# Narrower score tiles, a three-product form of two convolutions, and two vector operations on GpSimd

### Which function is being tuned?

```python
# tokenizer; x: [128, 128, 64, 3], convolutions 5 x 3 (pad 2, 1), 5 x 2, 5 x 2 over (64, width), channels are the 128 tokens
h = layernorm(x.reshape(b, t, j * 3), ln0_g, ln0_b).reshape(b, t, j, 3)
h = relu(conv2d(h, conv1_w, conv1_b, ((2, 2), (1, 1))))
h = layernorm(h.reshape(b, t, j * 3), ln0_g, ln0_b).reshape(b, t, j, 3)
h = relu(conv2d(h, conv2_w, conv2_b, ((2, 2), (0, 0))))
h = layernorm(h.reshape(b, t, j * 2), ln1_g, ln1_b).reshape(b, t, j, 2)
h = relu(conv2d(h, conv3_w, conv3_b, ((2, 2), (0, 0))))
...
res = layernorm(res, ln1_g, ln1_b)
return res @ out_w + out_b
# attention, 8 heads of 8
scores = einsum('bhqd,bhkd->bhqk', q, k) / sqrt(dk)
p_ = softmax(where(mask, scores, -1e+32), axis=-1) * mask
distcum = cumsum(p_, axis=-1)
disttotal = p_.sum(-1, keepdims=True)
dist = sqrt(clip((disttotal - distcum) * pos, 0.0))
total_effect = clip(exp(dist * gamma), 1e-05, 100000.0)
scores = where(mask, scores * total_effect, -1e+32)
p = softmax(scores, axis=-1)
```

### What was edited?

- Scores: key copies of 4 heads instead of 8, each score product on 32 rows of queries and keys (4 heads) instead of 64, 256 columns instead of 512, in the order of `tiles`.
- First two convolutions: a three-product form. GpSimd subtracts the middle input column from its neighbours (`cd1`, `cd2`), TensorE multiplies the differences by single taps and the middle column by the sum of two taps (`w1s`, `w2s`), ScalarE copies that shared product out of PSUM (`rc1`, `rc2`), and VectorE adds it to two output columns in PSUM (`sum1`, `sum2`).
- The subtraction of the second maximum (`x2`) and the norm of the result (`normed3`) move from VectorE to GpSimd.
- Most steps run one turn earlier, and the order of the work on every engine is new; statistics buffers are doubled.

The diff's core:

```diff
+    w1s, w2s = sb("w1s", [128, 5, 128]), sb("w2s", [128, 5, 128])
...
+    cd1, cd2 = sb("cd1", [128, 2, 2, 2, J + 4]), sb("cd2", [128, 2, 2, 2, J + 4])
+    rc1, rc2 = sb("rc1", [128, 2, 2, J]), sb("rc2", [128, 2, 2, J])
...
+    KT = sb("KT", [128, 4, T])
+    hm = sb("hm", [128, 4])
...
+    c1 = psum[:, 5].rearrange("p (w g j) -> p w g j", w=4, g=2)
+    c2 = psum[:, 6, 0:384].rearrange("p (w g j) -> p w g j", w=3, g=2)
...
+    tiles = [(0, 0, 0, S0, 0, True), (1, 1, 0, S2, 0, True), (0, 1, 0, S1, 0, True), (1, 1, 2, S2, 256, False), (0, 1, 2, S1, 256, False), (1, 0, 0, S0, 256, False)]
...
+                w1v, w2v = w1[:].rearrange("p (h w) o -> p h w o", w=3), w2[:].rearrange("p (h w) o -> p h w o", w=2)
+                link(dve.tensor_tensor(w1s[:], w1v[:, :, 1], w1v[:, :, 2], ALU.add))
+                link(dve.tensor_tensor(w2s[:], w2v[:, :, 0], w2v[:, :, 1], ALU.add))
...
+            normed3_n = counter(pool, "normed3_n")
 
             def body(t, par, live):
-                if live(4):
-                    after(pool, s["dist1"], t - 3)
-                    after(pool, s["recip1"], t - 3)
-                    for k, (e, n) in enumerate(zip(parts(Dd[:, (par - 4) % 2]), (HALF, T))):
-                        i = pool.tensor_tensor(e, e, spread(rT[:, (par - 4) % 2, 8 * k:8 * k + 8], n), ALU.mult)
+                if live(1):
+                    after(pool, s["normed1"], t)
+                    after(pool, s["conv2"], t - 2)
+                    pool.tensor_tensor(cd2[:, (par - 1) % 2], cin2[:, (par - 1) % 2, 0:3:2], cin2[:, (par - 1) % 2, 1].unsqueeze(1).to_broadcast([128, 2, 2, J + 4]), ALU.subtract).then_inc(s["cd2"], 1)
+                if live(5):
+                    after(pool, s["max2"], t - 4)
+                    for k, (e, n) in enumerate(zip(parts(Dd[:, (par - 5) % 2]), (HALF, T))):
+                        i = pool.tensor_tensor(e, e, spread(mx[:, (par - 5) % 2, 1, 8 * k:8 * k + 8], n), ALU.subtract)
+                    i.then_inc(s["x2"], 1)
+                if live(0):
+                    after(pool, s["normed0"], t + 1)
+                    after(pool, s["conv1"], t - 1)
+                    pool.tensor_tensor(cd1[:, par % 2], cin1[:, par % 2, 0:3:2], cin1[:, par % 2, 1].unsqueeze(1).to_broadcast([128, 2, 2, J + 4]), ALU.subtract).then_inc(s["cd1"], 1)
+                if live(1):
+                    after(pool, s["res_turned"], t - 2)
+                    counted(pool, normed3_n, ready, s["var3"], s["rstd3"])
+                    for g in range(2):
+                        i = pool.tensor_scalar(resn[:, (par - 1) % 2, g], y3[:, (par - 1) % 2, g].rearrange("p h j -> p (h j)"), mv[:, 3, (par - 1) % 2, g, 0:1], rstd[:, 3, (par - 1) % 2, g:g + 1],
+                                              ALU.subtract, ALU.mult)
+                    i.then_inc(s["normed3"], 1)
+                if live(2):
+                    after(pool, s["h_tok"], t - 1)
+                    pool.tensor_tensor(h_all[:, bass.ds(t - 2, 1)].rearrange("p u s d -> p (u s) d"), hcur[:, (par - 2) % 2], unit[:], ALU.mult).then_inc(s["h_kept"], 1)
+                if live(3):
+                    after(pool, s["dist1"], t - 2)
+                    after(pool, s["recip1"], t - 2)
+                    for k, (e, n) in enumerate(zip(parts(Dd[:, (par - 3) % 2]), (HALF, T))):
+                        i = pool.tensor_tensor(e, e, spread(rT[:, (par - 3) % 2, 8 * k:8 * k + 8], n), ALU.mult)
                     i.then_inc(s["d_ready"], 1)
-                if live(4):
-                    after(pool, s["h_tok"], t - 3)
-                    pool.tensor_tensor(h_all[:, bass.ds(t - 4, 1)].rearrange("p u s d -> p (u s) d"), hcur[:, (par - 4) % 2], unit[:], ALU.mult).then_inc(s["h_kept"], 1)
-            each_pair(pool, 4, body, 4, 12)
+            each_pair(pool, 5, body, 4, 12)
...
+                    after(dve, s["rc2"], t)
+                    dve.tensor_tensor(c2[:, 0:2], c2[:, 0:2], rc2[:, (par - 1) % 2].unsqueeze(1).to_broadcast([128, 2, 2, J]), ALU.add).then_inc(s["sum2"], 1)
...
+                    after(dve, s["rc1"], t + 1)
+                    dve.tensor_tensor(c1[:, 0:2], c1[:, 0:2], rc1[:, par % 2].unsqueeze(1).to_broadcast([128, 2, 2, J]), ALU.add).then_inc(s["sum1"], 1)
...
-                    after(dve, s["max2"], t - 4)
-                    for k, (e, n) in enumerate(zip(parts(Dd[:, (par - 5) % 2]), (HALF, T))):
-                        i = dve.tensor_tensor(e, e, spread(mx[:, (par - 5) % 2, 1, 8 * k:8 * k + 8], n), ALU.subtract)
-                    i.then_inc(s["x2"], 1)
...
-                    after(dve, s["var3"], t - 1)
-                    after(dve, s["rstd3"], t - 1)
-                    after(dve, s["res_turned"], t - 3)
-                    for g in range(2):
-                        i = dve.tensor_scalar(resn[:, (par - 2) % 2, g], y3[:, (par - 2) % 2, g].rearrange("p h j -> p (h j)"), mv[:, 3, (par - 2) % 2, g, 0:1], rstd[:, 3, (par - 2) % 2, g:g + 1],
-                                              ALU.subtract, ALU.mult)
-                    i.then_inc(s["normed3"], 1)
...
+                    after(act, s["conv2"], t)
+                    after(act, s["sum2"], t - 2)
+                    act.activation(rc2[:, (par - 1) % 2], c2[:, 2], ACT.Copy).then_inc(s["rc2"], 1)
...
+                    after(act, s["conv1"], t + 1)
+                    after(act, s["sum1"], t - 1)
+                    act.activation(rc1[:, par % 2], c1[:, 3], ACT.Copy).then_inc(s["rc1"], 1)
...
+                    for h in range(4):
                         i = act.activation(KT[:, h], S0[:, 0:T], ACT.Copy, scale=hm[:, h:h + 1])
                     i.then_inc(s["KT"], 1)
...
+                    after(pe, s["normed1"], t)
+                    after(pe, s["act2"], t - 1)
+                    for kh in range(5):
+                        i = pe.matmul(c2[:, 2], w2s[:, kh], cin2[:, (par - 1) % 2, 1, :, kh:kh + J], start=kh == 0, stop=kh == 4, skip_group_check=True)
...
+                    after(pe, s["cd2"], t)
+                    for kh in range(5):
+                        for w in range(2):
+                            i = pe.matmul(c2[:, w], w2[:, kh * 2 + w], cd2[:, (par - 1) % 2, w, :, kh:kh + J], start=False, stop=kh == 4, skip_group_check=True)
+                    i.then_inc(s["conv2"], 1)
...
+                    after(pe, s["normed0"], t + 1)
+                    freed(pe, t, (s["h_tok"], 2), (s["resT"], 2), (s["act1"], 1))
+                    for kh in range(5):
+                        pe.matmul(c1[:, 1:3], w1[:, kh * 3], cin1[:, par % 2, 0:2, :, kh:kh + J], start=kh == 0, stop=False, skip_group_check=True)
+                        i = pe.matmul(c1[:, 2], w1[:, kh * 3 + 1], cin1[:, par % 2, 2, :, kh:kh + J], start=False, stop=False, skip_group_check=True)
...
+                    after(pe, s["cd1"], t + 1)
+                    for kh in range(5):
+                        pe.matmul(c1[:, 3], w1s[:, kh], cin1[:, par % 2, 1, :, kh:kh + J], start=False, stop=kh == 4, skip_group_check=True)
+                        pe.matmul(c1[:, 0], w1[:, kh * 3 + 1], cd1[:, par % 2, 0, :, kh:kh + J], start=False, stop=kh == 4, skip_group_check=True)
+                        i = pe.matmul(c1[:, 1], w1[:, kh * 3 + 2], cd1[:, par % 2, 1, :, kh:kh + J], start=False, stop=kh == 4, skip_group_check=True)
+                    i.then_inc(s["conv1"], 1)
...
-                    for bank, k, h0, n in ((S0, 0, 0, HALF), (S1, 1, 0, T), (S2, 1, 4, T)):
+                    for n, (rows, k, h0, bank, at, first) in enumerate(tiles):
+                        keys, heads = (T, 2) if k else (HALF, 4)
+                        if n == 5:
+                            after(pe, s["s_low"], t - 1)
                         for g in range(2):
-                            r = slice(64 * g, 64 * g + 64)
-                            pe.matmul(bank[r], QT[r, HALF * k:HALF * k + HALF], KT[r, h0:h0 + 512 // n, 0:n], start=True, stop=False, skip_group_check=True)
+                            r = slice(64 * g + 32 * rows, 64 * g + 32 * rows + 32)
+                            i = pe.matmul(bank[64 * g:64 * g + 64, at:at + 256], QT[r, HALF * k:HALF * k + HALF], KT[r, h0:h0 + heads, 0:keys], start=first, stop=False, skip_group_check=True)
...
-                        i = pe.matmul(c1[:, 1:3], w1[:, kh * 3 + 0], cin1[:, (par - 1) % 2, 0:2, :, kh:kh + J],
-                                      start=False, stop=False)
...
-                        i = pe.matmul(c1[:, 0:2], w1[:, kh * 3 + 2], cin1[:, (par - 1) % 2, 1:3, :, kh:kh + J],
-                                      start=False, stop=kh == 4)
...
-                        i = pe.matmul(c1, w1[:, kh * 3 + 1], cin1[:, par % 2, 0:3, :, kh:kh + J],
-                                      start=kh == 0, stop=False)
...
-                        i = pe.matmul(c2, w2[:, kh * 2 + 0], cin2[:, (par - 1) % 2, 0:2, :, kh:kh + J], start=kh == 0, stop=False)
...
```

(93 more changed lines are left out.)

554 lines of the change are left out of this document (247 added, 307 removed).

### What did one profiled run look like?

The page is one execution under the profiler, slowest core; times in us unless marked ns, Lnnn a source line. Parts: engine busy times, 40 slices in busy tenths (PEclk is TensorE's granted clock), DMA queues, the critical chain, the costliest instruction groups (busy, mean ns, idle before and its releaser), DMA issues. The chain is left out here.

```text
span 3099.1 us, 69268 instructions
## 1 busy us (share of the span) xinstructions
PE 2917.6 (94%) x23056; PEld 2343.6 (76%) x23120; DVE 2531.7 (82%) x7846; ACT 1875.5 (61%) x4485; POOL 739.4 (24%) x1372
## 2 busy tenths in 40 slices
PE   5999999999999999999999997579999999999998
PEld 3778778778778778787787785468877778787786
DVE  3799899999999899999999987248877777777784
ACT  1565656655656656566566655257767776776674
POOL 0011011110110110110110111135544445454442
PEclk9999999999999999999999996569999999999998
DMA  2000000000000000000000000100000000000000
GB/s 85 9 9 7 9 9 6 9 9 6 9 9 6 9 8 7 9 7 9 9 7 9 9 1 1 37 1 10 15 14 14 13 12 13 13 13 11 13 14 17
DMA packets 51739, 36.83 MB, mean 12 GB/s; under 512 B 23574, under 2 KB 50456, under 8 KB 51352
## 3 DMA queue, kind: packets, MB, share of 16 engines
q1 hardware_dynamic: 51480, 33.40, 4.1%
HBM read 29.18 MB, written 4.19 MB: 11 GB/s over the span
## 5 line engine op out<-in xcount | busy, mean ns | idle before, releaser
L351 POOL TENSOR_TENSOR ta_Dd<-ta_Dd,ta_rT 128x512 f32<-128x512 f32 (+1 forms) x128 | 187.5, 1483 | 1711.1 <-DVE ta_Dd L463 1711.1
L808 PE MATMUL psum<-ta_cin,ta_w 128*128 128x384 f32 x640 | 223.7, 495 | 14.6 <-DVE ta_cin L513 10.5
L636 ACT ACTIVATE ta_KT<-psum,ta_hm 128x128 f32<-128x128 f32 x512 | 138.9, 382 | 145.9 <-PE psum L755 145.9
L405 DVE TENSOR_TENSOR_SCAN ta_R<-ta_cont,ta_E 128x1536 f32<-128x1536 f32 x64 | 214.9, 3357 | 0.6 <-ACT ta_E L585 0.6
L665 ACT ACTIVATE ta_Ss<-psum 128x1536 f32<-128x1536 f32 x64 | 92.8, 1450 | 185.7 <-PE psum L802 185.7
L808 PEld LDWEIGHTS psum<-ta_cin,ta_w 128*128 128x128 f32 x640 | 116.4, 190 | 98.1 <-DVE ta_cin L513 26.4
L799 PE MATMUL psum<-ta_KT,ta_QT 64*64 64x512 f32 x768 | 182.6, 609 | 0.8 <-ACT ta_QT L654 0.8
L402 DVE SCALAR_TENSOR_TENSOR ta_Dd<-ta_Dd,ta_Ss 128x1536 f32<-128x1536 f32 x64 | 112.5, 1758 | 75.4 <-ACT ta_Dd L577 75.4
L750 PE MATMUL psum<-ta_cin,ta_w 128*128 128x256 f32 x640 | 165.9, 410 | 3.6 <-DVE ta_cin L443 3.6
L727 PE MATMUL psum<-ta_cin,ta_w 128*128 128x128 f32 x1280 | 159.8, 279 | 0.0
L710 PE MATMUL psum<-ta_cin,ta_w 128*128 128x128 f32 x1280 | 155.6, 276 | 0.0
(11 more groups left out here) (291 smaller groups left out, 8165.9 us busy)
## 6 DMA issues: line engine op xcount, KB each, us to landing
ta_xin<-in_x_dram SPq DMA_DIRECT2D x64, 192.0 KB, 2.4
ly_wsel<-in_r_wr_dram SPq DMA_DIRECT2D x64, 129.0 KB, 2.1
out_dram<-ly_fin SPq DMA_DIRECT2D x128, 32.0 KB, 2.0
ta_w<-in_w_dram SPq DMA_DIRECT2D x1, 1280.0 KB
ta_w<-in_w_dram SPq DMA_DIRECT2D x1, 960.0 KB
ta_posg<-in_c_pos_dram SPq DMA_DIRECT2D x1, 768.0 KB
ta_cont<-in_c_cont_dram SPq DMA_DIRECT2D x1, 768.0 KB
ta_w<-in_w_dram SPq DMA_DIRECT2D x1, 640.0 KB
```

The source lines that it names most:

```text
L351: i = pool.tensor_tensor(e, e, spread(rT[:, (par - 4) % 2, 8 * k:8 * k + 8], n), ALU.mult)
L405: dve.tensor_tensor_scan(R[:, 0:SA][:, ::-1], cont[:, ::-1], E1[:, ::-1], 0.0, ALU.mult, ALU.add).then_inc(s["scanned"], 1)
L808: i = pe.matmul(c1, w1[:, kh * 3 + 1], cin1[:, par % 2, 0:3, :, kh:kh + J], start=kh == 0, stop=False)
```

### How long did it take before?

| | |
|---|---|
| median of 3 runs | 3093.07 us (3090.16 to 3095.26) |
| the profiled execution | 3100.97 us |
| its span | 3099.1 us |
| busy over the span | PE 2917.6 (94%), DVE 2531.7 (82%), ACT 1875.5 (61%), POOL 739.4 (24%) |
| 600 to 1200 us, inside the first stage | PE 593.19, PEld 469.76, DVE 546.50, ACT 363.25, POOL 69.19 us busy of 600; granted clock 0.99 |
| 2400 to 3000 us, inside the second stage | PE 574.69, DVE 473.88, ACT 426.02, POOL 300.60 us busy of 600 |

### What was predicted before the run?

TensorE bounds before, VectorE after: 24.2 us of work, 2 of stalls and 0.6 of gaps and waits make some 26.8 us a pair; 2.2 us saved times 64 pairs takes 141 us off, giving 2952 us, range 2860 to 3050.

### Did it help?

Change in run time: +2.2%.

The kernel became slower: 3158.57 us (3152.66 to 3172.62) against 3094.16 us (3090.16 to 3096.77), a ratio of 1.0216 with an interval of 1.018 to 1.0252. The prediction said 2952 us, faster. The profiled execution took 3152.66 us, its span was 3150.8 us.

A forecast was written before the change was run, and what follows sets the result against it.

The forecast's parts named there:

- by columns in the convolutions: First stage, TensorE: first convolution from 8.2 to 7.15 us a pair, second from 4.7 to 3.6, priced by matmul columns.
- four-way score tiles: First stage, TensorE: twelve 256-column score products on 32 rows, four at once, estimated to save 1.4 of 2.8 us a pair.
- 0.6 us of gaps: First stage: 0.6 us a pair added to VectorE's work for gaps and waits.
- 2 of stops: First stage: 2 us a pair added back for VectorE operations that stand still while GpSimd works.
- The two PSUM sums: First stage, VectorE: two added PSUM sums of 256 elements, estimated at about 0.45 us each.
- forecast at 8.5 us a pair: First stage: GpSimd's work estimated to go from 3.4 to about 8.5 us a pair.
- VectorE now the bound: First stage: VectorE, with stalls, gaps and waits, bounds a pair at some 26.8 us; TensorE falls to some 25.1.
- The rival to slower: First stage: GpSimd's added 5 us stop VectorE one for one, chain opens waits; 29.7 us a pair, 3138 us; slower 0.12.
- the new chain: First-stage convolution: GpSimd, TensorE, ScalarE, VectorE, ScalarE in sequence, said in the slower case to open waits.

### Why was the prediction wrong?

The prediction was 2952 us, 141 us faster; measured were 3158.57 us, 64 us slower than before (ratio 1.0216).

**The main cause: TensorE's work shrank, and its clock took the gain back.** The prediction had TensorE fall from 28.6 to 25.1 us a pair, by columns in the convolutions and by four-way score tiles. The work did shrink so: at full clock, in a pair of a run with five added products and the two moved operations back on VectorE, TensorE's own work was 25.25 us and the scores took 1.52 us instead of 2.79. The step that failed is that all of it was priced at the full clock that the kernel before had. After the change some 6.7 us of every pair ran at half the clock (granted 0.50, though in the pair looked at TensorE was busy in all of it), where the scores took 2.83 us and the output projection 1.12 instead of 0.56. Busy time was 28.3 us a pair against 28.8 before: by that one pair, some 3.0 of some 3.5 us saved were lost. Running 6.7 us at half clock accounts for up to half of that stretch, 3.35 us.

That the clock costs this time was shown from the other side. With the two operations back on VectorE, the first stage ended at 2117.6 us at a clock of 0.86. Adding 2.65 us of useless products to each pair raised the clock to 0.98 and brought the end forward to 2082.8. The products also filled 1.7 us a pair in which TensorE had waited for the result's norm, but that alone would have left 31.2 us of TensorE work in a pair that took 30.17. With the same products added to the kernel after, and nothing else, TensorE's busy time rose by 0.6 us a pair and not by 2.65, at a clock of 0.99: some 2 us were given back there.

**Why slower, and not only unchanged: new waits of TensorE.** The prediction allowed 0.6 us of gaps. TensorE's idle time grew from 0.33 to 1.60 us a pair: in the 1500 us from 300 to 1800 us, 36.5 us of waits for the result's norm on GpSimd, 20.3 at turns of the loop, where before there were 5.8, and 15.3 of issue ahead of the masks (8.1 before). So 0.5 us less busy and 1.27 more idle make 0.76 us a pair, and 29.92 us against 29.16. The norm's two operations of 128 elements took 3.06 us on GpSimd in the pair looked at, against 1.32 on VectorE before. GpSimd is not that much slower: one takes 0.79 us alone, but the first began in every pair beside VectorE's 1.71-us product of 1536 elements and ended 0.84 or 1.16 us behind it. Nor does the move alone make the wait: with both operations back on VectorE, the norm behind that same product, TensorE waited 81.4 us for it. What the wait goes with is the norm's place behind that product; moving it elsewhere was not tried.

**VectorE did not get lighter.** The prediction summed it from 26.4 to 24.2 us plus 2 of stops; its busy time went from 26.6 to 27.4. The two PSUM sums were sized well (0.83 us against 0.9). The stops were not: three normalization steps took 6.0 us a pair instead of 2.35, so some 3.7 of stops; where one began behind GpSimd's 3-us multiplication or subtraction, it ended with it. One relief was left out: the 16-element product that stood still before fell from 1.33 to 0.175 us. GpSimd itself was forecast at 8.5 us a pair and had 10.9. Here the mechanism was named and its price was too low.

**"VectorE now the bound" was wrong for this kernel.** With GpSimd's subtraction left out but for 4 columns of each head, and VectorE's sum of the attention output moved a turn later, VectorE's busy time fell from 1372 to 1313 us of 1500 and it waited 99.9 us for TensorE; the kernel was only 10 us faster than after, hardly clear of the noise, and TensorE was still busy 28.35 us a pair at a clock of 0.87. With the subtraction alone so cut the median was 23 us lower, so the stops did cost something, though far less than the loss. VectorE's limit is near, though: with the clock back at 0.99 by the same added products, but VectorE left as the change has it, the kernel took 3218.7 us, and VectorE waited 120.5 of 1500 us for the output projection that they delayed. With the clock at 0.98 and both operations back on VectorE, VectorE was busy 28.2 of 30.17 us a pair, and TensorE waited 26.7 us of 1500 for it.

**The rival to slower.** It said 29.7 us a pair and 3138 us, from GpSimd stopping VectorE one for one and from waits in the new chain. The pair is close (29.92), in part by luck, as the mechanism holds only in part: GpSimd's stops are real, but the wall was TensorE at a lower clock. Its chance, 0.12, was too small, since a sum that leaned on full clock throughout had no margin for it.

**What stays open.** What makes the clock fall is not settled. In the kernel before, two halves of the second convolution stood between the narrow products, and the clock was 0.99; after, value products, projections and scores follow each other. But the five useless products, on all 128 rows, held the clock in two runs (0.99, 0.98) and not in two others, where TensorE was nearly full (0.93, 0.94), and wider value products left it at 0.90. No run had the full clock without added work, so the gain that was forecast was never seen as time.

### What carries over to other kernels?

A saving on TensorE is worth its columns only if the clock stays. When a change regroups the work so that narrow products follow each other, read the granted clock in slices of 1 us around them, and price both levels in the range. Work moved to GpSimd is not gone from VectorE: list which VectorE operations will stand beside each GpSimd operation, and count them as long as that one. Look at it the other way too: a GpSimd operation that begins beside a long VectorE one can end behind it, as the norm did here, and TensorE waited for that norm.

### What did the runs show of the hardware that was not expected?

- GpSimd's operations differ in whom they stop. Beside its 3.01-us subtraction VectorE's pair of normalization steps took 3.15 us. Its norm (a tensor with two scalars for each partition) did not stop VectorE: two steps that began beside it took 0.74 us. It was stopped by VectorE: where VectorE's 1536-element product of 1.71 us was running first, the norm's first operation took 1.96 to 2.36 us and ended 0.84 or 1.16 us behind the product; alone one takes 0.79. The Trainium skill ("SBUF — State Buffer", Who interferes with whom) states that a VectorE instruction with two SBUF inputs contends with a GpSimd instruction that reads SBUF, and that one waits for the whole of the other. The trace agrees for GpSimd's tensor-tensor operations, and for the norm where VectorE's product ran first. It differs for the VectorE steps that began beside the norm, which reads SBUF too; here the measurement decides.
- More work on TensorE made the kernel faster: with the two operations on VectorE, five useless products a pair took the median from 3167.64 to 3138.84 us.
- The second stage, whose code no edit touched, took 1049 to 1050 us in the three variants of after that have the two operations back on VectorE, and 1089 to 1094 in before (which has them there too), after and the other six. Between 2400 and 3000 us the clock was 0.96 before, 0.97 in after and 1.00 in the three. After also has this row among its waits, and the three have none like it:

```profile
DVE ly_hcur L1078 <- POOL ly_hres L1016: 16.9, 9, 2.0
```

VectorE waits there for GpSimd's first operation of a loop turn, about 2 us each time. Before has such a row too (19.2 us, 9 times), and so have the other six. Why the first stage's program changes this wasn't tried. Whoever compares such kernels should do it stage by stage.
